# Last node's result: read by ScalarE, bias added on GpSimd, stores issued by SyncE

**Profiler page.** How to read it: one execution, slowest core, us unless ns; L and a number is a source line. 1 busy time by engine, 2 the same in 40 slices (tenths; PEclk the granted TensorE clock), 3 DMA queues, 4 the chain that set the end, 5 groups by cost and what they waited for, 6 DMA issues and landing times.

```text
span 1024.6 us, 26783 instructions
## 1 busy us (share of the span) xinstructions
PE 975.5 (95%) x9705; PEld 698.4 (68%) x9705; DVE 836.5 (82%) x1805; ACT 724.2 (71%) x1602; POOL 449.1 (44%) x874
## 2 busy tenths in 40 slices
PE   7989999998799999999999999999999999999995
PEld 4765656555577777777777777677777777777773
DVE  5466777765689998888888899988888888888896
ACT  3345666655477777787787778878777777787775
POOL 4522222224343334434444348854434435544355
PEclk9889999999899999999999999999999999999998
DMA  9100000003676667767676677876767767767641
GB/s 235 36 1 0 2 0 0 0 1 48 87 111 102 96 100 111 106 106 110 102 111 109 99 113 114 118 110 109 110 99 113 108 101 111 106 105 110 103 70 38
DMA packets 72407, 87.33 MB, mean 85 GB/s; under 512 B 11642, under 2 KB 45950, under 8 KB 72286
## 3 DMA queue, kind: packets, MB, share of 16 engines
q1 hardware_dynamic: 70686, 83.69, 53.1%
q0 software_dynamic: 800, 1.98, 1.1%
q10 hardware_dynamic: 800, 0.05, 0.1%
HBM read 6.90 MB, written 2.10 MB: 9 GB/s over the span
## 4 chain that ended last, share of the span: by engine, by line
PE 75%; DVE 10%; ACT 6%; issue 5%; POOL 3%; DMA 0%; DVEq 0%; ACTq 0%; POOLq 0%
PE bank L1292 73%; ACT region L820 2%; DVE region L1158 1%; DVE region L1090 1%; PE bank L1629 1%; POOL hl L591 1%; DVE region L974 1%; DVE region L1085 1%; POOL out L664 1%; ACT region L796 1%; DVE region L1078 1%; DVE region L1039 1%; DVE region L1070 1%; ACT region L690 0%; DVE region L939 0%
## 5 line engine op out<-in xcount | busy, mean ns | idle before, releaser
L1158 DVE TENSOR_REDUCE region<-bank 128x2 f32<-128x512 f32 x768 | 489.2, 679 | 82.4 <-PE bank L1292 80.6
L820 ACT ACTIVATE region<-bank 128x512 f32<-128x512 f32 x768 | 406.4, 599 | 29.8 <-PE bank L1292 18.6
L1292 PE MATMUL bank<-st 48*128 48x256 f32 x3072 | 310.4, 326 | 5.7 <-DVE region L1158 4.7
L1292 PEld LDWEIGHTS bank<-st 48*128 48x128 f32 x3072 | 243.6, 189 | 20.4 <-DVE region L1158 5.7
L591 POOL TENSOR_TENSOR hl<-qk,one_col 128x512 fp32r<-128x512 f32 x96 | 100.1, 1043 | 358.2 <-ACT qk L785 358.2
L1292 PE MATMUL bank<-region 128*32 128x256 f32 (+3 forms) x3554 | 250.0, 377 | 2.2 <-ACT region L820 0.7
L1292 PEld LDWEIGHTS bank<-region 128*32 128x32 f32 (+2 forms) x3554 | 130.8, 117 | 85.4 <-issue 16.5
L1292 PE MATMUL bank<-mst,ones 64*128 64x512 bf16 x768 | 150.4, 386 | 0.0
L594 POOL TENSOR_TENSOR hl<-qk,hl 128x512 fp32r<-128x512 f32 x96 | 123.7, 1288 | 7.5
L842 ACT ACTIVATE mrows<-bank 24x256 bf16<-24x256 bf16 x96 | 35.8, 373 | 125.9 <-PE bank L1629 125.9
L1292 PEld LDWEIGHTS bank<-mst,ones 64*128 64x128 bf16 x768 | 37.1, 92 | 55.6 <-ACT region L820 26.3
(11 more groups left out here) (194 smaller groups left out, 1267.9 us busy)
## 6 DMA issues: line engine op xcount, KB each, us to landing
st<-hl SPq DMA_DIRECT2D x576, 128.0 KB, 4.4
out<-xall POOLq DMA_DIRECT2D x14, 128.0 KB, 4.1
mst<-mrows SPq DMA_DIRECT2D x96, 12.0 KB
xall<-in_L_attn_hidden_states SPq DMA_DIRECT2D x1, 768.0 KB, 8.2
cst<-in_constants SPq DMA_DIRECT2D x1, 514.5 KB, 4.1
xT<-in_L_ffn_Wq SPq DMA_DIRECT2D x1, 384.0 KB
xT<-in_L_ffn_Wk SPq DMA_DIRECT2D x1, 384.0 KB
xT<-in_L_ffn_Wv SPq DMA_DIRECT2D x1, 384.0 KB
```

Of the source, the lines that this page charges most:

```text
L820: act.activation(to, x_bank(x, k, e)[:, :].rearrange("p (j q) -> p j q", j=2), ACT.Exp).then_inc(B["exp_ok"], 1)
L1158: dve.tensor_reduce(mx[s.n % 2][:, to:to + 2], s_bank(s, k, e)[:, :].rearrange("p (j k) -> p j k", j=2), AX_X, ALU.max, negate=True).then_ ...
L1292: return pe.matmul(o, w, x, start=start, stop=stop, skip_group_check=skip)
```

**Timings so far.**

| what | value |
|---|---|
| time, median of 3 runs | 1024.43 us (1022.36 to 1027.62) |
| profiled execution: time, span | 1026.44 us, 1024.6 us |
| mean granted TensorE clock | 0.984 |
| PE, DVE, ACT, POOL busy | 95%, 82%, 71%, 44% of the span |
| chain that ended last: PE, DVE, ACT, issue, POOL | 75%, 10%, 6%, 5%, 3% |
| L834, ScalarE copy of 128x256 from PSUM | 401 ns, 96 times |
| L664, the store issued on GpSimd | 14 times, 128 KB each, 4.1 us from issue to landing |
| L506, head stacks issued on SyncE | 576 times, 4.4 us to landing |
| L1185, VectorE's sum with the bias | 16 times, 412 ns, from 599.1 to 1017.6 us |

**Computes.**

```python
nodes = {-1: inputs}
for c in range(6):
    nsrc = min(c + 1, 5)
    q = ew[c, 0] * (nodes[c - 1] @ We[eq] + be[eq])
    k = ew[c, 1] * (nodes[snode] @ We[ek] + be[ek])
    v = ew[c, 2] * (nodes[smid] @ We[ev] + be[ev])
    o = _mha(q, k, v, Wq[c], Wk[c], Wv[c], Wo[c])     # softmax over 256 keys, 8 heads
    nodes[c] = act_w[c] * o + q
x = x + _layernorm(nodes[5], ln_g, ln_b)
```

**Modification.** For batches 0 to 13, bank 7 is no longer read by one VectorE instruction that adds the bias. ScalarE copies it in slot t-6, behind its last exponentials, and GpSimd adds the bias in place one slot later, behind the split of the maxima; VectorE's statistics wait for that. TensorE's wait for the bank is on ScalarE's copy. The stores of these batches are issued by SyncE at the end of its part of the slot, no longer by GpSimd behind its split of queries and keys. Batches 14 and 15 keep VectorE's sum.

```diff
--- before.py
+++ after.py
@@ -308,12 +308,12 @@
                   "xT_ps xT_ok t1_ok xa_ok")
 
         B = names("qk_ps v_ps2 qk_ok hi_ok lo_ok vals_ok s_ps max_ok mhi_ok mrest_ok mmid_ok mlo_ok mt_ps mt_ok x_ps exp_ok pv_ok "
-                  "node_ok vones off_ok out_ok out_stored last_stored")
+                  "node_ok vones off_ok fin_read fin_sum out_ok out_stored last_stored")
 
         A.update(chain("ln1", "bn1 mv1 ve_ok rl ra rb rc rstd1_ok"))
         A.update(chain("rms2", "ve2_ok r2l r2a r2b r2c rstd2_ok"))
         A.update(chain("ln2", "bn2 mv2 ve3_ok r3l r3a r3b r3c rstd3_ok"))
-        B.update(chain("fsum", "fin_read fbn fag_ok"))
+        B.update(chain("fsum", "fbn fag_ok"))
         B.update(chain("fin", "frl fra frb frc frd fr_ok fnb_ok fyn_ok"))
         B.update(chain("fout", "fg_ok"))
         A.update(chain("logsig", "zb_ok za_ok e_ok l_ok gl_ok"))
@@ -522,6 +522,9 @@
                     maxima_rows(m)
                 if at_slot(t, 1) is not None:
                     stack(at_slot(t, 1))
+                if v is not None and v.last and v.f < LATE:
+                    sp.wait_ge(B["out_ok"], v.f + 1)
+                    sp.dma_start(out_d[v.f], xall[:, v.f * KT:v.f * KT + KT, :]).then_inc(B["out_stored"], 16)
 
             for t in range(EARLY):
                 phase(*stages(t))
@@ -531,6 +534,7 @@
                     sp.wait_ge(E[f - LATE]["done"], t + 1)
                     sp.dma_start(out_d[f][:, t:t + 1, :], xall[:, f * KT + t:f * KT + t + 1, :]).then_inc(B["last_stored"], 16)
             sp.wait_ge(B["last_stored"], 16 * KT * (BATCH - LATE))
+            sp.wait_ge(B["out_stored"], 16 * LATE)
 
 
         @block.gpsimd
@@ -647,9 +651,18 @@
 
 
 
+            def bias_last(z):
+
+                y = fy[z.f % FYS]
+                pool.wait_ge(S["prep_d"], 1)
+                pool.wait_ge(B["fin_read"], z.f + 1)
+                pool.tensor_tensor(y, y, nb5[:, :].unsqueeze(1).to_broadcast([P, KT, D]), ALU.add).then_inc(B["fin_sum"], 1)
+
             def phase(t, a, s, m, x, d, z, w, v):
                 if m is not None:
                     split_maxima(m)
+                if z is not None and z.last and z.f < LATE:
+                    bias_last(z)
                 if w is not None and w.last and w.f < LATE:
                     final_root(pool, w)
                 if v is not None and v.last and v.f < LATE:
@@ -659,14 +672,10 @@
                     last_offset(z)
                 if a is not None:
                     split(a)
-                if v is not None and v.last and v.f < LATE:
-                    pool.wait_ge(B["out_ok"], v.f + 1)
-                    pool.dma_start(out_d[v.f], xall[:, v.f * KT:v.f * KT + KT, :]).then_inc(B["out_stored"], 16)
             pool.wait_ge(L["ln_in"], 32)
             for t in range(1, EARLY):
                 phase(*stages(t))
             node_slots(phase)
-            pool.wait_ge(B["out_stored"], 16 * LATE)
 
 
         @block.scalar
@@ -819,6 +828,13 @@
                     to = probT[x.n % 2][:, kt * H:kt * H + H, :].rearrange("p (j s) q -> p j s q", s=2)[:, 2 * g:2 * g + 2, e, :]
                     act.activation(to, x_bank(x, k, e)[:, :].rearrange("p (j q) -> p j q", j=2), ACT.Exp).then_inc(B["exp_ok"], 1)
 
+            def copy_last(z):
+
+                act.wait_ge(B["node_ps"].sem, B["node_ps"].at(z.n))
+                if z.f >= FYS:
+                    act.wait_ge(B["fyn_ok"].sem, B["fyn_ok"].at(z.f - FYS))
+                act.activation(fy[z.f % FYS], bank[OUT][:, T:2 * T].rearrange("p (t d) -> p t d", t=KT), ACT.Copy).then_inc(B["fin_read"], 1)
+
             def copy_node(z):
 
                 act.wait_ge(B["node_ps"].sem, B["node_ps"].at(z.n))
@@ -882,6 +898,8 @@
                     exps(x, 3)
                 if d is not None and not d.last:
                     copy_node(d)
+                if d is not None and d.last and d.f < LATE:
+                    copy_last(d)
                 if m is not None:
                     copy_vals(m)
                 if w is not None and w.last and w.f < LATE:
@@ -1183,11 +1201,11 @@
                 if z.f >= FYS:
                     dve.wait_ge(B["fyn_ok"].sem, B["fyn_ok"].at(z.f - FYS))
                 dve.tensor_tensor(fy[z.f % FYS], bank[OUT][:, T:2 * T].rearrange("p (t d) -> p t d", t=KT),
-                                  nb5[:, :].unsqueeze(1).to_broadcast([P, KT, D]), ALU.add).then_inc(B["fin_read"].sem, 1)
+                                  nb5[:, :].unsqueeze(1).to_broadcast([P, KT, D]), ALU.add).then_inc(B["fin_read"], 1)
 
             def final_stats(z):
 
-                dve.wait_ge(B["fin_read"].sem, B["fin_read"].at(z.f))
+                dve.wait_ge(B["fin_sum"], z.f + 1)
                 for t in range(KT):
                     k = dve.bn_stats(fst[:, t, :], fy[z.f % FYS][:, t, :])
                 k.then_inc(B["fbn"].sem, 1)
@@ -1201,7 +1219,7 @@
             def late_stats(k):
 
                 y = fy[(LATE + k) % FYS]
-                dve.wait_ge(B["fin_read"].sem, B["fin_read"].at(LATE + k))
+                dve.wait_ge(B["fin_read"], LATE + k + 1)
                 for t in range(KT):
                     n = dve.bn_stats(fst[:, t, :], y[:, t, :])
                 n.then_inc(B["fbn"].sem, 1)
@@ -1245,9 +1263,8 @@
                     dve.tensor_tensor(xall[:, at, :], y[:, t, :], xall[:, at, :], ALU.add).then_inc(E[k]["done"], 1)
 
             def phase(t, a, s, m, x, d, z, w, v):
-                if z is not None and z.last:
+                if z is not None and z.last and z.f >= LATE:
                     final_sum(z)
-                if z is not None and z.last and z.f >= LATE:
                     late_stats(z.f - LATE)
                 if s is not None:
                     maxes(s, 0)
@@ -1636,7 +1653,7 @@
                 if d.n > 0:
                     old = Step(d.n - 1)
                     if old.last:
-                        pe.wait_ge(B["fin_read"].sem, B["fin_read"].at(old.f))
+                        pe.wait_ge(B["fin_read"], old.f + 1)
                     else:
                         pe.wait_ge(B["node_ok"], old.nodes())
                 for g in range(2):

```

**Predicted.** The prediction took GpSimd to bound the first stretch where last nodes finish and a nearly full VectorE to cost time in the second; 1.4 + 0.9 + 0.8 = 3.1 us, from 1024.4 to 1021.3 us, range 1017.5 to 1025.5.

**After the run.** The edit hardly moved the run time (-0.42%).

| | before | after |
|---|---|---|
| time, median | 1024.68 us (20 runs) | 1022.46 us (20 runs) |
| ratio, 95% interval | | 0.9958 (0.9945 to 0.9972), some 4.3 us less |
| profiled execution: time, span | 1026.44 us, 1024.6 us | 1022.95 us, 1021.1 us |
| PE, DVE, ACT, POOL busy, us | 975.5, 836.5, 724.2, 449.1 | 975.0, 831.2, 728.0, 446.8 |
| store | GpSimd, 14 issues, 4.1 us to landing | SyncE, 14 issues, 4.4 us to landing |

The ratio compares all runs; 4.3 us is 0.42% of 1024.68 us, and its interval is 2.9 to 5.6 us. The medians alone differ by only 2.2 us and the means by 3.9 us (1025.1 and 1021.2 us): the times of each kernel spread over 6 to 7 us and lie in clusters, after the change near 1019 and 1023 us.

The account below looks back on a forecast made before the run.

Parts of the forecast that it names:

- The chain runs through GpSimd, and the store's 0.80 us stands in it.: First of two stretches in which last nodes finish: waits run through GpSimd, not TensorE, including 0.80 us issuing the store.
- The two slots that have a store and no bias gain 0.45 us each.: First stretch where last nodes finish: two slots with a store and no bias gain 0.45 us each, 0.9 us.
- The six slots that also hold the bias gain only 0.2 to 0.3 us, 1.4 us in all: First stretch: six slots holding bias, root and store, limited by GpSimd, gain 0.2 to 0.3 us each, about 1.4 us.
- The second stretch gains 0.8 us: Second stretch where last nodes finish, without GpSimd splits: VectorE loses a 0.41 us sum per slot; about 0.8 us gained.
- ScalarE's copy would delay TensorE by up to 0.4 us in 14 slots, 1027 us.: All 14 slots: copy ahead of the next exponentials delays TensorE by most of 0.4 us; gain lost, 1027 us.
- Sum 3.1 us, 1021.3 us.: Whole kernel: gains of 1.4, 0.9 and 0.8 us add to 3.1 us, from 1024.4 to 1021.3 us.

**Why the prediction held, and which term of it was too small.**

**The main cause.** The change made the kernel 0.42% faster (ratio 0.9958, 0.9945 to 0.9972), and by the stages of the traces nine tenths of it (3.9 of 4.4 us) come from moving the stores' issue off GpSimd. In the kernel before, GpSimd spent about 0.80 us on issuing one store, between its split of the queries and keys and its split of the next maxima. In eight slots this delayed the transposes of the maxima, with them TensorE's following work and ScalarE's copies, and so GpSimd's next split: a closed loop of 8.10 to 8.16 us, against the 7.61 us for which TensorE alone is busy in a middle slot. With the stores alone moved to SyncE these eight slots took 61.15 us instead of 65.09 us, 3.94 us less, against 3.95 us with the whole change; the kernel took 0.9972 of its time before (0.9953 to 0.9991). The loop, from the chain of waits of the kernel before (start us, us, what; L613 to L619 split the maxima, L1629 transposes them, L820 are ScalarE's exponentials, L784 and L785 its copies of queries and keys, L591 is GpSimd's next split; GpSimd issued the store at 631.25 us):

```profile
632.07 0.24 POOL mxp L613
...
632.97 0.23 POOL mxp L619
633.20 0.04 issue
633.24 0.28 PE bank L1629 x2
633.53 0.60 PE bank L1292 x6
634.13 0.52 ACT region L820
634.64 0.44 issue
635.09 1.09 ACT region L820 x2
636.18 0.36 ACT qk L784
636.54 0.37 ACT qk L785
...
637.05 1.05 POOL hl L591
```

- *The chain runs through GpSimd, and the store's 0.80 us stands in it.* Right: with the store moved, the chain of this stretch is TensorE's alone. The Trainium skill, page "DMA: Bandwidth & Descriptors", section "SWDGE vs HWDGE vs iDMA", says that the descriptors of a transfer issued from GpSimd are computed by software on its own cores, and those of one issued from SyncE by dedicated hardware; the traces agree: the profile counts 1.98 MB in a software queue before and 0.14 MB after, GpSimd's issue takes 0.76 to 0.82 us, and in the eight slots its next instruction starts 0.78 to 0.85 us after the issue began. SyncE's issue of the same store takes 0.59 us in the median, and no engine is shown waiting behind it.
- *The two slots that have a store and no bias gain 0.45 us each.* Right in size: 8.13 to 7.61 us and 8.10 to 7.61 us.
- *The six slots that also hold the bias gain only 0.2 to 0.3 us, 1.4 us in all, since GpSimd then limits them at 7.87 to 7.95 us.* This is the term that was mis-sized. They gained 0.5 us each, 2.9 us in all, and came down to 7.63 to 7.68 us. GpSimd is indeed full there: one more add of the same shape behind the bias raised five of the six slots by 0.65 to 0.70 us. But it fills them at about 7.64 us, 0.23 us under the lower of the two figures, and TensorE takes the same time: the chain of waits is TensorE's, and with the stores alone moved and no bias on GpSimd these slots are just as long. Two things make up 0.22 of the 0.23 us. The bias was priced at 0.78 us, as much as the gain, an operation of the same shape, and a gap. It takes 0.68 us in GpSimd's line (632.74 to 633.42 us): the next instruction does not read its result and starts before its modelled end. Behind the gain, whose result is read next, it is 0.81 us. The other 0.12 us lie between the start of the root and the next split, 3.53 us instead of 3.65 us without the wait. Before, one tiny operation of the root (L450) took 0.43 us where its neighbours take 0.20 us; after, another (L452) took 0.31 us. The estimate subtracted terms from one slot of the old schedule and carried this longer stretch along.
- *The second stretch gains 0.8 us, because VectorE is 98% busy there and loses 0.41 us a slot.* Half right. Only 0.5 us came, and not from VectorE's share: the slots between 971 and 986 us stayed at 7.64 to 7.67 us, with or without its sum, so VectorE did not set them. The gain comes from the wait of 0.50 us that ended at 999.85 us, in which TensorE's product of the values stood behind VectorE's sum for bank 7; in the 15 us around it (990 to 1005 us) VectorE was busy for 12.15 us only. The chain of waits runs there over VectorE's maxima (to 999.38 us) and the sum behind them. With ScalarE's copy the two products around it start 6.91 us instead of 7.48 us apart; the next slot gives 0.15 us back (6.08 us instead of 5.93 us to the next such product). There the product starts in the same moment as GpSimd's bias, which the trace shows waiting for ScalarE's copy, and by the program TensorE's product waits for that copy too:

```profile
1001.71 0.44 ACT L836 ACTIVATE region<-bank 128x256 f32<-128x256 f32 x1
...
1002.29 0.73 POOL L659 TENSOR_TENSOR region<-region,nb 128x256 f32<-128x256 f32 x1 [0.25 <-ACT region L836]
1002.29 1.93 PE L1309 MATMUL bank<-region 128*32 128x256 f32 x32
```

With the stores alone moved, the wait remained (0.51 us) and the end was not shorter.

- *ScalarE's copy would delay TensorE by up to 0.4 us in 14 slots, 1027 us.* It did not: ScalarE's copy takes 0.39 us, and none of the slots it was added to became longer by more than 0.01 us, but for the one with 0.15 us, where by these rows TensorE waited for the bank and not for exponentials.
- *Sum 3.1 us, 1021.3 us.* By the ratio it was 4.3 us, by the stages of the two traces 4.4 us. The missing 1.3 us are the 1.5 us that the six slots gained beyond their term and 0.1 us in the other two, less 0.3 us that the second stretch did not bring. The forecast held by a wide range: 1017.5 to 1025.5 us also takes in the time of the kernel before, so the time alone says little of the mechanism, and what bears it out is the kernel with the stores alone moved.

Copy and bias alone, with the stores left on GpSimd, were no gain: 1.3 us lost in the eight slots, 0.45 us won at the end, 1.0013 of before (0.9996 to 1.0030) by the times. Together with the moved stores they gave their 0.5 us at the end and cost nothing in the eight slots.

The bias costs GpSimd 0.73 us where VectorE took 0.41 us for the same shape (reading the bank), 1.8 times as much. The Trainium skill, page "GPSIMD Engine Reference", section "Engine selection", puts GpSimd at about twice VectorE's time for operations with two inputs; the trace agrees roughly.

**What to carry to other kernels.**

Follow the chain of waits in the slots that are longer than the others, not the share of busy time: GpSimd was busy 44% of the span and set eight slots, VectorE was busy 98% of a window and set no slot in it. The issue of a transfer is an instruction of the engine that issues it; put it on an engine that has nothing waiting behind it. An estimate of an engine's new limit made by adding and taking away operations in one old slot should use distances from start to start, taken where the neighbours are those of the new order: the same shape cost 0.68 us where the next instruction did not read its result and 0.81 us where it did. An instruction that is stretched in the old slot may be stretched less in the new one.

**What the runs showed of the hardware that was not expected.**

Most small GpSimd operations of the last nodes' roots (128x2) take 0.18 to 0.23 us, but nearly every root has one that takes 0.25 to 0.48 us. Which one depends on the schedule: before, it was L450 in six slots in a row (0.43 us at 634.32 us), after, L452 (0.31 us at 634.87 us), with a second 128x256 add behind the bias L444 (0.37 us at 644.00 us). In all five traces it is the one that meets VectorE's multiplication of two tiles (L1169 before):

```profile
634.27 0.42 DVE L1169 TENSOR_TENSOR region<-cst,region 128x256 f32<-128x256 f32 x1
...
634.32 0.43 POOL L450 TENSOR_TENSOR region<-region 128x2 f32<-128x2 f32 x1
```

Of the 560 such operations in the five traces, 64 start while this multiplication runs; all 64 are long and end 0.04 to 0.08 us after it. Two more of 0.48 us start together with it. The other 494 take 0.23 us at most, also the 48 during which the multiplication starts. No run moved it by itself, so this is read from the traces and not shown by an experiment.

The store took about as long to land from either engine, 4.1 us in the median from GpSimd and 4.4 us from SyncE, although on SyncE it lies in the same queue as six stack transfers of each slot.
